# DLRM tower on one core: embedding columns stored in blocks of four samples, ten one-hot tables instead of eleven, a new step order, fourteen warm-up matmuls

## The diff under test

`cols` changes from feature-major ([feature][sample], with 2064 bytes between features) to blocks: [block of four samples][feature][sample in the block]. The 27 vectors of one sample are now 16 bytes apart, an eviction writes runs of four samples 432 bytes apart, and the dense part of the MLP reads such runs. One 1250-row table moves from the one-hot way to the gathers (ten one-hot, sixteen gathered, 64 gathers, all groups of four features). The order of the steps changes, and before the first pair matmul of the last tile TensorE runs 14 matmuls on a constant tile, whose results nobody reads.

```diff
@@ -33,7 +33,7 @@
 TR = 125
 ROWS = [1000, 1000, 12500, 125000, 1000, 1250, 12500, 1000, 12500, 12500, 1250, 12500, 1000, 1250,
         1250, 1000, 1000, 12500, 12500, 1250, 1250, 12500, 1250, 1000, 1000, 1250]
-N_ONEHOT = 11
+N_ONEHOT = 10
 SPLIT = N_ONEHOT - 2
 ONEHOT = sorted(range(len(ROWS)), key=lambda f: ROWS[f])[:N_ONEHOT]
 GATHERED = [f for f in range(len(ROWS)) if f not in ONEHOT]
@@ -45,20 +45,23 @@
 KH = KMAX // 2
 WARM = 5
 WARM_ON = 5
-COLS = TILES * P + 4
+WARM_END = 14
+BLK = 4
+TBLK = P // BLK
 TB = 3
 RING = 2
 
 
 
 SCHEDULE = """
-    onehot onehot dense onehot group onehot group onehot group onehot group onehot group
-    onehot group onehot group front back group front
-    gram gram gram back gram gram gram back gram gram back group
-    gram gram gram gram group mlpd gram gram gram gram group group
-    gram mlpz gram mlpz gram mlpz gram mlpz gram mlp2 gram mlp2 gram mlp2 gram mlp2 group mlpd mlp3
-    mlpz mlpz group mlpz mlpz mlp2 mlp2 mlp2 mlp2 group mlpd mlp3 mlpz mlpz group
-    gram mlpz gram mlpz gram mlp2 gram mlp2 gram gram gram gram mlp2 mlp2 mlpd mlp3
+    onehot onehot dense onehot group onehot group onehot group onehot group onehot onehot
+    group group front back group front
+    gram gram gram back gram gram group gram back gram gram back
+    gram gram gram gram group mlpd gram gram gram gram group
+    mlpz mlpz group mlpz mlpz mlp2 mlp2 mlp2 mlp2 group mlpd mlp3
+    gram gram gram mlpz gram gram mlpz gram mlpz gram gram mlpz group mlp2 mlp2 mlp2 mlp2 mlp3 mlpd group
+    mlpz mlpz mlpz mlpz group mlp2 mlp2 group
+    gram mlp2 gram gram mlp2 gram gram mlp3 gram gram gram mlpd
     mlpz mlpz mlpz mlpz mlp2 mlp2 mlp2 mlp2 mlp3
 """
 OHB = 4
@@ -121,7 +124,7 @@
         const_sb = sb("const_sb", [P, C_END])
         dense_sb = sb("dense_sb", [P, TILES, D])
         emb = sb("emb", [P, TILES, len(GATHERED), D])
-        cols = sb("cols", [D, NF, COLS])
+        cols = sb("cols", [D, TILES * TBLK, NF, BLK])
         ids_row = sb("ids_row", [N_ONEHOT, TILES * P], i32)
         ids_near = sb("ids_near", [TR, TB, TILES * P])
         ids_f16 = sb("ids_f16", [IDK, TILES * P], f16)
@@ -232,19 +235,20 @@
             s = moves[n]
             if s[0] == "group":
                 at = 1 + N_ONEHOT + GRP * s[2]
-                return cols[:, at:at + len(GROUPS[s[2]]), s[1] * P:(s[1] + 1) * P]
+                return cols[:, s[1] * TBLK:(s[1] + 1) * TBLK, at:at + len(GROUPS[s[2]]), :].rearrange("d w f r -> d f w r")
             if s[0] in ("front", "back"):
-                return cols[:, 1 + s[1], FRONT] if s[0] == "front" else cols[:, 1 + s[1], BACK]
-            return cols[:, 0 if s[0] == "dense" else 1 + s[1], 0:TILES * P]
+                half = TILES * TBLK // 2
+                return cols[:, 0:half, 1 + s[1], :] if s[0] == "front" else cols[:, half:2 * half, 1 + s[1], :]
+            return cols[:, :, 0 if s[0] == "dense" else 1 + s[1], :]
 
         def column_in(n):
             s = moves[n]
             if s[0] == "group":
                 k = len(GROUPS[s[2]])
-                return bank_of(n)[:, 0:k * P].rearrange("d (f p) -> d f p", p=P)
+                return bank_of(n)[:, 0:k * P].rearrange("d (f w r) -> d f w r", r=BLK, w=TBLK)
             if s[0] in ("front", "back"):
-                return bank_of(n)[:, 0:TILES * P // 2]
-            return bank_of(n)[:, :]
+                return bank_of(n)[:, 0:TILES * P // 2].rearrange("d (w r) -> d w r", r=BLK)
+            return bank_of(n)[:, :].rearrange("d (w r) -> d w r", r=BLK)
 
         def pair_rows(t):
 
@@ -404,7 +408,8 @@
                             pe.wait_ge(s_z, HALVES * (t - 1) + half + 1)
                     for g in range(GS * sub, GS * (sub + 1)):
                         for q in range(QUADS):
-                            x = cols[:, :, t * P + QG * q + g]
+                            at = t * P + QG * q + g
+                            x = cols[:, at // BLK, :, at % BLK]
                             h = g - GH * half
                             last = nc.tensor.matmul(
                                 gram[half][32 * q:32 * q + NF, NF * h:NF * (h + 1)], x, x,
@@ -422,11 +427,14 @@
                         pe.wait_ge(s_h1d, t)
                     for m in range(N1):
                         o = h1_ps[m // 2][:, (m % 2) * P:(m % 2 + 1) * P]
-                        nc.tensor.matmul(o, w1d_sb[:, m * P:(m + 1) * P], cols[:, 0, t * P:(t + 1) * P],
+                        nc.tensor.matmul(o, w1d_sb[:, m * P:(m + 1) * P], cols[:, t * TBLK:(t + 1) * TBLK, 0, :],
                                          start=(m % 2 == 0), stop=False, skip_group_check=True)
                 elif s[0] == "mlpz":
                     _, t, m = s
                     if m == 0:
+                        if t == TILES - 1:
+                            for _ in range(WARM_END):
+                                nc.tensor.matmul(ring[0][:, :], warm[:, 0:P], warm[:, :], start=True, stop=True)
                         pe.wait_ge(s_zt[t % 2], 16 * (t // 2 + 1))
                     o = h1_ps[m // 2][:, (m % 2) * P:(m % 2 + 1) * P]
                     for c in range(ZC):
```

## What the kernel has to compute

```python
combined = jnp.concatenate([dense[:, None, :], e], axis=1)      # 512 x 27 x 128
inter = jnp.einsum('bfd,bgd->bfg', combined, combined)
iu, ju = jnp.triu_indices(27, k=1)
z = inter[:, iu, ju].reshape(512, -1)                           # 512 x 351
h = jnp.concatenate([z, dense], axis=1)                         # 512 x 479
h = jnp.maximum(h @ W_top1 + b_top1, 0.0)                       # 512 x 512
h = jnp.maximum(h @ W_top2 + b_top2, 0.0)                       # 512 x 256
y = h @ W_top3                                                  # 512 x 1
```

## Where the time went without the edit

| | |
|---|---|
| median of 3 runs | 120.66 us (120.6 to 121.34) |
| profiled execution: its own time / span | 118.96 us / 116.9 us |
| mean granted TensorE clock | 0.985 |
| TensorE busy | 106.2 us (91%), 1541 matmuls |
| VectorE busy | 59.0 us (50%) |
| ScalarE busy | 57.3 us (49%) |
| GpSimd busy | 62.3 us (53%) |
| one-hot matmuls (L330), busy | 60.9 us in 224 |
| gram matmuls (L409), busy | 18.3 us in 1024 |
| evictions ring to `cols` on ScalarE, mean | 528 ns, 128x512 and smaller |
| chain that ended last | TensorE 86%, DMA 6%, ScalarE 3% |

### Profiler output for the unedited kernel

One profiled execution on the slowest core, in us unless ns is written; L12 is line 12 of the kernel. 1 busy time (PEld: TensorE's weight loads), 2 busy tenths in 40 slices (PEclk: granted clock), 3 DMA queues, 4 the chain that ended last, 5 costly groups with the idle time before them and its releaser, 6 DMA issues.

```text
span 116.9 us, 3617 instructions
## 1 busy us (share of the span) xinstructions
PE 106.2 (91%) x1541; PEld 87.9 (75%) x1541; DVE 59.0 (50%) x141; ACT 57.3 (49%) x89; POOL 62.3 (53%) x64
## 2 busy tenths in 40 slices
PE   5899999999999999999989977999999989961992
PEld 2167777778768768798879966888999968961991
DVE  4388995898898897995033033022401101540011
ACT  2598999999999999895010323010222220010100
POOL 0777777777777777777677677677300000000000
PEclk9999999999999999999999999999999999998599
DMA  2999887366889999521222352352122000022000
GB/s 76 226 264 247 205 230 202 80 212 186 196 258 241 205 240 226 148 51 45 49 56 63 122 123 58 123 122 58 50 78 57 6 0 6 0 79 62 0 0 1
DMA packets 7997, 13.58 MB, mean 116 GB/s; under 512 B 3973, under 2 KB 5125, under 8 KB 7982
## 3 DMA queue, kind: packets, MB, share of 16 engines
q1 hardware_dynamic: 5872, 9.29, 30.4%
q0 software_dynamic: 1920, 3.94, 13.7%
q10 hardware_dynamic: 190, 0.14, 0.5%
HBM read 12.50 MB, written 0.85 MB: 114 GB/s over the span
## 4 chain that ended last, share of the span: by engine, by line
PE 86%; DMA 6%; ACT 3%; DVE 1%; issue 1%; ACTq 1%; DVEq 0%
PE ring L330 23%; PE gram L409 15%; PE h_ps L330 15%; PE h_ps L434 12%; PE h_ps L452 6%; PE h_ps L316 4%; PE ring L387 4%; PE h_ps L387 3%; PE h_ps L425 2%; DMA pick_sb<-pick 2%; DMA zt<-z_dram 2%; ACT cols L528 2%; PE ring L351 2%; DMA z_dram<-z 2%; PE h_ps L460 1%
## 5 line engine op out<-in xcount | busy, mean ns | idle before, releaser
L303 POOL DMA_INDIRECT emb<-tbl,ids_sb x60 | 62.1, 1034 | 20.5 <-issue 18.0
L576 DVE TENSOR_SCALAR onehot<-ids_near 125x512 fp32r<-125x512 f32 x70 | 26.4, 434 | 4.3 <-ACT ids_near L479 4.2
L409 PE MATMUL gram<-cols 128*27 128x27 f32 x1024 | 18.3, 226 | 2.1 <-ACT cols L528 1.8
L409 PEld LDWEIGHTS gram<-cols 128*27 128x27 f32 x1024 | 16.1, 150 | 4.8 <-ACT cols L528 2.5
L330 PE MATMUL ring<-onehot,table_hi 125*128 125x512 f32 (+1 forms) x70 | 19.5, 369 | 0.0
L434 PE MATMUL h_ps<-zt,w1z_sb 117*128 117x128 f32 (+1 forms) x96 | 14.7, 305 | 3.6 <-DMA zt<-z_dram 3.6
L330 PE MATMUL ring<-onehot,table_lo 125*128 125x512 f32 (+1 forms) x70 | 17.6, 344 | 0.0
L434 PEld LDWEIGHTS h_ps<-zt,w1z_sb 117*128 117x128 f32 (+1 forms) x96 | 13.0, 212 | 4.0 <-DMA zt<-z_dram 3.7
L604 DVE COPY z<-gram 128x208 f32<-128x208 f32 x8 | 3.0, 375 | 25.5 <-PE gram L409 25.5
L563 DVE TENSOR_TENSOR table_lo<-table,table_hi 125x512 fp32r<-125x512 f32 (+1 forms) x22 | 15.5, 703 | 0.5 <-ACT table_hi L511 0.5
L490 ACT ACTIVATE distance<-ids_near,const_sb 125x512 f32<-125x512 f32 x22 | 14.6, 717 | 0.0
(11 more groups left out here) (39 smaller groups left out, 94.9 us busy)
## 6 DMA issues: line engine op xcount, KB each, us to landing
table<-tbl SPq DMA_DIRECT2D x8, 448.0 KB
table<-tbl SPq DMA_DIRECT2D x2, 560.0 KB
emb<-tbl,ids_sb POOLq DMA_INDIRECT x60, 5.3
z_dram<-z SPq DMA_DIRECT2D x4, 208.0 KB
w1z_sb<-w1z SPq DMA_DIRECT2D x1, 702.0 KB
zt<-z_dram SPq DMA_DIRECT2D x4, 175.5 KB
w_sb<-w SPq DMA_DIRECT2D x1, 512.0 KB
table<-tbl SPq DMA_DIRECT2D x2, 224.0 KB
```

Source lines behind the costliest of these rows:

```text
L303: nc.gpsimd.indirect_dma_start(emb[:, t, n, :], None, tables[f], bass.IndirectOffsetOnAxis(ap=ids_sb[:, t, f:f + 1], axis=0),).then_inc(s_ ...
L409: last = nc.tensor.matmul(gram[half][32 * q:32 * q + NF, NF * h:NF * (h + 1)], x, x, start=True, stop=True, tile_position=(0, 32 * q))
L576: last = nc.vector.tensor_scalar(onehot[:, h % OHB, c, :], ids_near[:, j % TB, :], float(row), None, ALU.is_equal)
```

## Timing with the edit

The kernel now needs 3.9% less time.

The changed kernel takes 115.76 us (median of four, 115.22 to 117.82) against 120.63 us of the kernel before in the same rounds: ratio 0.961, 95% interval 0.951 to 0.972. The forecast was 115.3 us, 112.8 to 118.0 us. The profiled execution took 115.22 us with a span of 113.4 us, 0.5 us less than its median; the one of before took 118.96 us, 1.7 us less than its median. So the two spans differ by 3.5 us only, less than the 4.9 us of the medians. Three of the four executions held the full clock and took 115.22 to 115.96 us; the fourth, at a mean granted clock of 0.985, took 117.82 us.

A forecast was written before the change was run, and what follows sets the result against it. It took ScalarE to bound the kernel until about 50 us, then TensorE. 2.8 us up to the last gram plus 1.3 us of clock gave 116.6 us; 1.3 us of layout made 115.3 us, range 112.8 to 118.0 us.

The forecast's parts named there:

- The early stage goes at ScalarE's pace: Until about 50 us ScalarE sets the pace; dropping the eleventh table starts the first gram near 51.2 us, 4.6 us won.
- the forecast's own rows: Before the first gram: last front needs VectorE's work of 49.3 us instead of ScalarE's one-hot of 53.5 us.
- Four more gathers end near 89 us: Gathers: four more at about 1.3 us each end near 89 instead of 83.5 us, just ahead of last tile's grams.
- the sum: Whole kernel: 2.8 us up to the last gram plus 1.3 us from the clock, 4.1 us, hence 116.6 us before layout.
- 46.0 us of work grow by 1.8 us: First to last gram on TensorE: backs 0.2 us shorter, transposes add 0.5 us, mlp2 and mlp3 about 1.5 us.
- The trip through DRAM stays at 6 us: Last tile, after the last gram: the trip through DRAM keeps its 6 us.
- The warm-up matmuls hold the clock and give 1.3 us: Last tile's DRAM trip: warm-up matmuls fill 3 us, so the clock should hold for the 24 pair matmuls, 1.3 us.
- Nearer features speed up the gram matmuls: Gram matmuls: nearer features give at most 2.6 us over 1024; half counted, 1.3 us, called the uncertain term.
- The bound of 2.6 us: Gram matmuls: most the layout can give over 1024, from 13.8 ns spacing against 11.3 ns for 27 columns at 2.4 GHz.
- Evictions into short runs cost about the same: Evictions into the new column layout: cost about as before, 0.53 us each.
- The rival: ScalarE's evictions: new strides double their 0.53 us, adding some 5 us, about 121.5 us; slower by over 1%: 0.04.
- the layout's term: Gram matmuls: the 1.3 us counted for nearer features, half of at most 2.6 us.

## Review

### Why the prediction was right, and where its terms were off

The main cause of the gain is the table that left the one-hot way: TensorE has 200 one-hot matmuls instead of 224, and its first gram starts 4.1 us earlier. It needs the new order, in which the gathers come in time. The second cause is the clock at the end. With eleven tables and all the rest of the change the kernel took 119.58 us against 115.76 us. With ten tables and nothing else of the change it took 119.76 us (120.35 us before); two of its four executions had a lower clock and the others took 117.86 and 118.77 us, so this gain is anything from nothing to 3%. With ten tables, the new order and the new layout, but without the warm-up matmuls, it took 117.9 us. So the table and the order together are worth about 2.5 us (120.35 to 117.9), and the warm-up matmuls about 2.1 us more. The order alone was not run; with eleven tables and the warm-up matmuls it brought the pairs 1.3 us later than the kernel before.

- *The early stage goes at ScalarE's pace, and a table less brings the first gram forward by 4.6 us, to 51.2 us.* The size was nearly right: 51.67 us, 4.1 us earlier, and back at 55.87 us with the eleventh table restored. The mechanism was not what the traces show. TensorE was busy 5.00 of 5 us in every stretch from 5 us to the first gram in the kernel before, its one-hot matmuls of 512 columns followed each other every 229 ns, and no wait of a one-hot matmul for ScalarE is listed. Up to the first gram it ran 194 one-hot matmuls before and 172 after; from each start to the next they took 42.1 us and 38.4 us, and one id matmul less took 0.36 us off. That is the whole 4.1 us: TensorE's own work. ScalarE, 4.91 of 5 us busy, was nearly as full, but the one-hot matrix that it finished at 53.5 us, to which the forecast tied the last front, held nothing up: the front's matmuls kept their 0.12 us spacing. In the changed kernel the last front waits 0.2 us for VectorE's low part of the table, and again not for ScalarE. By the forecast's own rows (53.5 to 49.3 us) the gain would have been 4.2 us, not 4.6 us. No run took a table's matmuls away and left its preparation, so this rests on the accounting. The order was part of it, which the prediction did not say: with ten tables in the old order the first gram started at 54.01 us, because TensorE waited 2.5 us for a gather of tile 1.
- *Four more gathers end near 89 us, just ahead of the last tile's grams.* Right: GpSimd's last one ran from 88.0 to 89.0 us, TensorE waited for none, and the last tile's grams began at 92.22 us. In the old order the same 64 gathers cost 3.8 us of waits, nearly all of the table's 4.1 us. That the order has this part to play was not in the sum.
- *From the first gram to the last, 46.0 us of work grow by 1.8 us.* The total was right (51.67 to 99.63 us are 48.0 us), its content was not. 1.9 us of it are two pauses inside the grams that the profile calls "issue" (0.3 us before), which nothing in the forecast had; waits of gram and dense matmuls for evictions fell by 1.4 us (2.6 to 1.2 us), as the groups now stand further ahead of what reads them; a wait of 0.7 us for tile 2's pairs is new. The rest, 1.0 us, is work, where 1.8 us were forecast.
- *The trip through DRAM stays at 6 us.* Right: from the last gram to the pairs' arrival 6.2 us.
- *The warm-up matmuls hold the clock and give 1.3 us.* Right in mechanism, small in size: 1.5 us against the kernel before by the traces (24 pair matmuls 2.94 us, 4.42 us before). Against the new order without them the median shows 2.1 us, since that order takes work out of the wait and leaves 5.07 us idle, where 3.60 us were. They don't hold the clock every time: one of the changed kernel's four executions had a mean clock of 0.985 and took 117.82 us. With the old layout and the same 14 the profile shows the clock low during the last tile (24 in 4.36 us) after 1.80 us of idle time, while with the new layout 2.06 us of idle time did no harm. The Trainium skill ("TensorE: Matmul & The Clock Gate", HAM oscillation) says that waits for data can send the array back to its slow clock and that the work behind them then starts cold; the traces agree, with 4.42 us against 2.94 us for the same 24 matmuls.
- *Nearer features speed up the gram matmuls, counted at 1.3 us.* This is the term that failed. 128 of them take 2.00 us at 16 bytes between features and took 1.98 us at 2064 bytes; with the old layout put back, 92 take 1.51 us, with the new one 1.53 us. The bound of 2.6 us was worked out from the column count alone, with no row to show that the distance between features costs anything. The Trainium skill ("SBUF — State Buffer", Door 1: The DMA port swizzle) says that consecutive accesses run at full bandwidth within one 16-byte line, and that crossing to a new line costs; at both strides each feature's value lies in a line of its own, so by that rule nothing would change, and the trace agrees: 13.9 ns and 13.8 ns from one to the next.
- *Evictions into short runs cost about the same.* Right: 128x512 on ScalarE took 592 ns, 587 ns before. The rival, evictions twice as long, is out.

That the forecast of 115.3 us fell so close to 115.76 us is partly luck: without the layout's term, which gave nothing, it would have been 116.6 us. The terms of the forecast add up to 5.4 us, the same terms measured in the traces to 3.5 us (4.1 us, less 1.9 us, less 0.2 us of trip, and 1.5 us), and the medians differ by 4.9 us. Most of what lies between is that the profiled execution of before was 1.7 us faster than its median and the changed kernel's only 0.5 us. What makes executions of one kernel differ by 2 us with the clock at full speed is open: with 21 warm-up matmuls they took 114.69 to 117.47 us.

### What to carry to other kernels

When two engines look full (here ScalarE at 4.91 of 5 us and TensorE at 5.00), read which of them waits for nothing before naming the one that sets the pace: the saving is counted in that engine's work. Moving work off it only pays if the replacement (here gathers 1.25 to 1.67 us apart) arrives where the order asks for it: count the deliveries that stand ahead of each step and reorder with the move, not after it. A wait that can't be shortened can be filled with work or with dummy matmuls, and filling matters more after useful work was taken out of it; filling it nearly to its end brought nothing more here (21 dummy matmuls, 116.31 us, against 14, 115.76 us). A gain in a layout should be counted only when some row shows that the old strides cost something.

### What the hardware showed that was not expected

Inside dense runs of gram matmuls TensorE stops for 0.2 to 1.4 us with nothing to wait for. In the changed kernel, in the one with the old layout and in the one without warm-up, the stops stand before the same matmuls of the stream: 704 matmuls, a stop, 760 more, a stop, then the rest. The first lasts 0.75, 0.60 and 0.21 us, the second 1.10, 1.10 and 1.12 us; both stand at the same places in the two runs with 21 warm-up matmuls, where the second lasts 1.06 and 1.37 us and shorter ones (0.2 us) stand between. With eleven tables the stream is another, and the stop lies in tile 2's grams (1.06 us) and not in the last tile's. The page lists the instructions' own DMA queue; below it is the same queue in the stretch from 96.5 to 98 us alone, just ahead of the second stop (98.24 to 99.34 us).

```profile
q8 instruction: 12, 0.20, 0.8%
...
q8 instruction: 1, 0.02, 4.8%
```

The queue moves 12 packets of 16,384 bytes, and the trace has the time of each. In all 15 stops of 0.17 us or more between two gram matmuls (every kernel of this case has one to four, but for the one with ten tables alone, which has none), TensorE goes on 1.36 to 1.59 us after the end of such a packet. Their places fit too. Counting TensorE's records (matmuls, weight loads and the sequencer's waits), the changed kernels' stops stand behind 1473, 1985, 2241, 2753 or 3009 of them, always a multiple of 256 apart, and 16,384 bytes over 256 records are 64 bytes each. So the stops stand where a packet of instructions is used up, in stages that use up matmuls at 14 ns each, and TensorE seems to wait there for its next instructions. No run changed the supply to test it; a run of grams broken up by longer matmuls at that place would tell.
